# Conditioning weights as the moving operand, once-used weights as one ternary matrix, and a new order of the whole program

## The diff under test

- The first model's conditioning weights Wc are now the moving operand and the 16 conditioning columns the stationary one. The result has 16 rows; what is needed by feature is copied to memory on the chip (cond_sb) and turned by small transposes (cond_T0, cond_T1). Wc comes in four column blocks.
- wa1, wa2, wa3 and wa4 become one bf16 matrix each with the entries -1, 0 and 1: a rounding pass (GpSimd for wa1 to wa3 and for half of the blocks of wa4, ScalarE for the other half) and two VectorE passes, and one matmul for each tile in place of two. wa0 stays as two matrices.
- The second model's own weights (wi, wf, wg, wo, wm2, then wm1) are loaded after those of its conditioning, and wm1 is rounded on GpSimd in place of ScalarE.
- Small inputs come in one load in place of six; ORDER is new throughout; the first steps of the second model wait for each weight separately.

The core of the diff (the list is cut to the first lines of either side):

```diff
-load_cond0 load_x:0 load_cond1 load_qkv load_g0 load_mlp load_x:1 ada_c ada0_sq ada0_z vec2 ada0_r cond_mm0 vec3
-ln1_moments:0 ada0_q ln1_rstd:0 ln1_norm:0 xn1T:0 cond_f0 hT:0 cond_mm1 q_mm:0 cond_f1 load_g1 abs_wa0 abs_wa1 rows0_turned
-qT:0 k_mm:0 v_mm:0 rows0_copy kT:0 store_rows0 sum0 mean0 s_mm:0 tern_wa0 tern_wa1 ada0_T score_max:0 ada0_qT exp:0 ada0_mm
-ln1_moments:1 ada0_y ln1_rstd:1 ada1_z load_rows0:0 load_rows0:1 abs_wa2 row_sums:0 ada1_sq abs_wa3 ada1_r v:0 xb:0 ada1_q
-probT_mm:0 load_x:2 load_a0 load_g3 load_wm1 load_g2 probT:0 load_rows0:2 vec4 ln1_norm:1 av_mm:0 ada1_T ln1_moments:2 x2:0
-ln1_rstd:2 ada1_qT xn1T:1 ln2_moments:0 sum1 xb:1 hT:1 mean1 ln1_norm:2 ln2_rstd:0 q_mm:1 load_x:3 tern_wa2 ln2_norm:0
...
+load_cond0 load_cond2 load_cond3 load_x:0 load_cond1 load_g0 ada_c load_qkv vec2 load_wa2 cond_mm0 ln1_moments:0 cond_sb0
+ada0_sq ada0_z ln1_rstd:0 cond_mm1 ada0_r ln1_norm:0 cond_T0 ada0_q xn1T:0 cond_mm2 cond_f0 hT:0 abs_wa0 abs_wa1 cond_mm3
+k_mm:0 load_a0 load_wa3 load_x:1 sum0 mean0 tern_wa0 ada0_T round_wa1 ada0_qT abs_a0 ada0_mm kT:0 q_mm:0 rows0_copy cond_sb2
+load_a7 ada0_y load_a1 ada1_sq store_rows0 cond_sb3 qT:0 ada1_r vec3 tern_wa1 s_mm:0 abs_wa2 v_mm:0 abs_wa3 ada1_z load_a3
+ada1_q abs_a1 load_rows0:0 load_mlp load_a2 load_a8 ln1_moments:1 load_rows0:1 ada1_T cond_T1 ada1_qT abs_a3 score_max:0
+ln1_rstd:1 sum1 v:0 xb:0 mean1 ada1_mm round_wa2 load_rows0:2 exp:0 load_x:2 row_sums:0 probT_mm:0 probT:0 round_wa3 tern_wa2
...
+        feat = sb("feat", [P, 20 + 4 * NB + 14])
+        tcT = feat[:, 20:20 + 4 * NB]
+        bq, bk, b1, b2 = (feat[:, 84 + o:84 + o + w] for o, w in ((0, C), (2, C), (4, HC), (12, C)))
...
-        wc = arena1[:, 4096:4096 + 4 * O6].rearrange("p (k n) -> p k n", k=4)
-        BELOW = {"wa0": arena0[:, X3_AT:X3_AT + 256].bitcast(bf16), "wa1": arena0[:, X3_AT + 256:X3_AT + 2048].bitcast(bf16),
-                 "wa2": tern["wm2"][:, 0:7, :].rearrange("p a b -> p (a b)"),
-                 "wa3": tern["wm1"][:, :, :].rearrange("p a b -> p (a b)")[:, 4 * D:4 * D + 2 * O6]}
-        abs_junk = take(1, C * O6, bf16)
+        wc = arena1[:, 3 * O6:7 * O6].rearrange("p (k n) -> p k n", k=4)
+        BELOW = {"wa0": arena0[:, X3_AT:X3_AT + 256].bitcast(bf16)}
+        abs_junk = take(1, O6, bf16)
+        weight_junk = tern["wm1"][:, :, :].rearrange("p a b -> p (a b)")
...
+        COND_COLS = [(D, 3 * D), (0, D), (4 * D, 6 * D), (3 * D, 4 * D)]
+        COND_ROWS = [(3, 0, 0, 2 * D), (4, 0, 0, D), (3, 0, 2 * D, 2 * D), (2, D, 4 * D, D)]
+        COND_TURNED = (2, 3)
+        COND_MM = (1, 2, 4, 5)
+        COND_T = (3, 6)
+        COND_DONE = COND_MM[3]
         COND_BANKS = (6, 7, 4)
...
-        GROUPS = [("wa0", "wa1"), ("wa2", "wa3"), ("wi", "wf", "wg", "wo"), ("wm1", "wm2")]
+        PLACE = {"wa0": arena1[:, 0:512], "wa1": arena1[:, 512:4096], "wa2": arena0[:, X3_AT + 256:X3_AT + 2048],
+                 "wa3": arena1[:, 3 * O6:5 * O6], "wm1": arena1[:, O6:O6 + 4096], "wm2": arena0[:, X3_AT + 2048:X3_AT + 4096],
+                 "wi": rows[:, 0:512], "wf": rows[:, 512:1024], "wg": rows[:, 1024:1536], "wo": rows[:, 1536:2048]}
+        GROUPS = [("wa0", "wa1"), ("wa2", "wa3"), ("wi", "wf", "wg", "wo", "wm2"), ("wm1",)]
...
-        BY_DVE = ["wa1", "wm1", "a6"]
-        BY_ACT = ["wa0", "wa2", "wa3", "wi", "wf", "wg", "wo", "wm2"] + [f"a{i}" for i in range(KC4) if f"a{i}" not in BY_DVE]
+        BY_ACT = ["wa0", "wa2", "wa3", "wi", "wf", "wg", "wo", "wm2", "wm1"]
+        BY_DVE = ["wa1", "a2", "a5", "a8"]
+        A4_ACT = [f"a{i}" for i in range(KC4) if f"a{i}" not in BY_DVE]
...
-        ROUND_POOL = ["wi", "wf", "wg", "wo", "wm2"]
-        ROUND_ACT = ["wm1"]
+        ROUND_POOL = ["wa1", "wa2", "wa3", "wi", "wf", "wg", "wo", "wm2", "wm1"]
+        B_ACT = [f"b{k}" for k in range(0, KC4, 2)]
+        B_POOL = [f"b{k}" for k in range(1, KC4, 2)]
...
             def ternary(n):
                 def signs(_):
                     place, j = rounding_place(dve, n)
-                    if n[0] == "w":
-                        out, below = tern_of(n), BELOW[n]
-                    else:
-                        k = int(n[1:])
-                        out, below = wa4_ternary(k), wa4_below(k)
-                        if k >= WOVEN:
-                            dve.wait_ge(s["woven_used"], k - WOVEN + 1)
-                    ve.tensor_scalar(out, place, winv[:, j:j + 1], 0.5, ALU.mult, ALU.is_gt).then_inc(s["wclip"], 1)
-                    if n[0] == "b":
-                        dve.wait_ge(s["wtern"], len(TERNARY_ORDER) + k)
+                    out, below = tern_of(n), BELOW[n]
+                    ve.tensor_scalar(out, place, winv[:, j:j + 1], 0.5, ALU.mult, ALU.is_gt).then_inc(s["wtern"], 1)
                     ve.tensor_scalar(below, place, winv[:, j:j + 1], -0.5, ALU.mult, ALU.is_lt).then_inc(s["wtern"], 1)
-                def part(_):
-                    if n in ROUND_POOL:
-                        dve.wait_ge(s["wmagic_pool"], ROUND_POOL.index(n) + 1)
-                    else:
-                        dve.wait_ge(s["wmagic"], ROUND_ACT.index(n) + 1)
+                def clipped(_):
                     out, place, done = tern_of(n), staged(n), TERNARY_ORDER.index(n)
+                    dve.wait_ge(s["wmagic_pool"], ROUND_POOL.index(n) + 1)
                     if n == "wm1":
                         dve.wait_ge(s["rows0_stored"], 16)
-                    ve.tensor_scalar(out, place, MAGIC, 1.0, ALU.subtract, ALU.min).then_inc(s["wclip"], 1)
-                    dve.wait_ge(s["wclip"], done + 1)
+                    ve.tensor_scalar(out, place, MAGIC, 1.0, ALU.subtract, ALU.min).then_inc(s["wtern"], 1)
+                    dve.wait_ge(s["wtern"], 2 * done + 1)
                     ve.tensor_scalar(out, out, -1.0, None, ALU.max).then_inc(s["wtern"], 1)
-                return part if n in ROUND_POOL + ROUND_ACT else signs
+                return signs if n in BELOW else clipped
+            def ternary4(k):
+                def part(_):
+                    n = f"b{k}"
+                    if n in B_ACT:
+                        dve.wait_ge(s["absum4_act"], len(A4_ACT) + B_ACT.index(n) + 1)
+                    else:
+                        dve.wait_ge(s["magic4_pool"], B_POOL.index(n) + 1)
+                    if k >= WOVEN:
+                        dve.wait_ge(s["woven_used"], k - WOVEN + 1)
+                    else:
+                        dve.wait_ge(s["ada_mm"], (2, 2, 3, 4, 4)[k])
+                    out = wa4_ternary(k)
+                    ve.tensor_scalar(out, second_place(k), MAGIC, 1.0, ALU.subtract, ALU.min).then_inc(s["wtern4"], 1)
+                    dve.wait_ge(s["wtern4"], 2 * k + 1)
+                    ve.tensor_scalar(out, out, -1.0, None, ALU.max).then_inc(s["wtern4"], 1)
+                return part
...
-            def cond_mm(h):
-                def part(_):
-                    pe.wait_ge(s["feat_loaded"], 96)
-                    pe.wait_ge(s["qkv_loaded" if h else "cond_loaded"], 64 if h else 16)
-                    for m in range(3 * C * h, 3 * C * (h + 1)):
-                        for k in range(4):
-                            last = te.matmul(bank[5 - h][:, m * NB:(m + 1) * NB], wc[:, k, m * P:(m + 1) * P], tcT[:, k * NB:(k + 1) * NB],
-                                             start=k == 0, stop=k == 3)
+            def cond_mm(j):
+                def part(_):
+                    bk_, at, _, size = COND_ROWS[j]
+                    pe.wait_ge(s["feat_loaded"], 32)
+                    pe.wait_ge(slot_sems[j], 16)
+                    if j == 2:
+                        pe.wait_ge(s["cond_sb"], 1)
+                    if j == 3:
+                        pe.wait_ge(s["cond_steps"], 1)
+                    for k in range(4):
+                        last = te.matmul(bank[bk_][0:NB, at:at + size], tcT[:, k * NB:(k + 1) * NB],
+                                         wc[:, k, COND_COLS[j][0]:COND_COLS[j][1]], start=k == 0, stop=k == 3)
                     last.then_inc(s["cond_mm"], 1)
                 return part
-            def rows0_turned(_):
-                pe.wait_ge(s["cond_steps"], 2)
-                for k in range(4):
-                    src = cond[:, k, :] if k < 2 else a1bv[:, k - 2, :]
-                    last = te.transpose(bank[6][0:NB, k * P:(k + 1) * P], src, ident[:, :])
-                last.then_inc(s["cond_mm"], 1)
+            def cond_turned(h):
+                chunks = ((2, 0), (3, 1), (4, 2), (5, 3)) if h == 0 else ((6, 8), (7, 9), (8, 4), (9, 5), (10, 6), (11, 7))
+                def part(_):
+                    pe.wait_ge(s["cond_sb"], 3 if h else 1)
+                    for m, k in chunks:
+                        last = te.transpose(bank[COND_TURNED[h]][:, m * NB:(m + 1) * NB], cond_rows[:, k * P:(k + 1) * P], ident[0:NB, 0:NB])
+                    last.then_inc(s["cond_mm"], 1)
+                return part
...
                     for k in range(K // P):
```

(91 more changed lines are left out.)

488 lines of the change are left out of this document (255 added, 233 removed).

## The computation

```python
cond = jnp.concatenate([t, c], axis=-1) @ Wc + bc
a1, g1, be1, a2, g2, be2 = jnp.split(cond[:, None, :], 6, axis=-1)
h = _layernorm(x, ln1_g, ln1_b) * (1.0 + g1) + be1
...
x = x + a1 * attn
h = _layernorm(x, ln2_g, ln2_b) * (1.0 + g2) + be2
h = jax.nn.gelu(h @ W1 + b1, approximate=False)
h = jax.nn.gelu(h @ W2 + b2, approximate=False)
x = x + a2 * h
```

```python
def _weight_quant(w):
    scale = 1.0 / jnp.clip(jnp.mean(jnp.abs(w)), 1e-05)
    return jnp.clip(jnp.round(w * scale), -1, 1) / scale
...
h = _bitlinear(cc, wa0, na0)
h = _hgrn_mlp(h, wa1, na1, wa2, na2)
h = _bitlinear(h, wa3, na3, ba3)
h = _rmsnorm(h, wr, 1e-06)
params = _bitlinear(h, wa4, na4, ba4)
s_msa, sc_msa, g_msa, s_mlp, sc_mlp, g_mlp = jnp.split(params, 6, axis=1)
mx = _layernorm(x) * (1 + sc_msa[:, None, :]) + s_msa[:, None, :]
...
```

## The kernel as it stood

| what | before |
|---|---|
| time, median of 3 runs (lowest to highest) | 778.1 us (772.68 to 779.45) |
| span of the profiled execution | 771.0 us |
| TensorE matmul (PE) busy | 650.5 us, 84% |
| VectorE (DVE) busy | 584.7 us, 76% |
| ScalarE (ACT) busy | 556.5 us, 72% |
| GpSimd (POOL) busy | 433.2 us, 56% |
| mean granted TensorE clock | 0.931 |
| chain that ended last: share of PE | 67% |

### Profiler output for the unedited kernel

The page is one execution under the profiler, slowest core; times in us unless marked ns, Lnnn a source line. Parts: engine busy times, 40 slices in busy tenths (PEclk is TensorE's granted clock), DMA queues, the critical chain, the costliest instruction groups (busy, mean ns, idle before and its releaser), DMA issues.

```text
span 771.0 us, 12750 instructions
## 1 busy us (share of the span) xinstructions
PE 650.5 (84%) x3682; PEld 511.3 (66%) x3709; DVE 584.7 (76%) x1429; ACT 556.5 (72%) x1200; POOL 433.2 (56%) x646
## 2 busy tenths in 40 slices
PE   4959788996865999999999999999999999865352
PEld 4937656574643787878888888878788886633121
DVE  1378476953669788989898888889898888886643
ACT  1137778137567699999999999999999988765330
POOL 1022231004559577686868696776868595765723
PEclk9979999998987899999999999999999999985776
DMA  8648028520001010110201010201202001000000
GB/s 280 274 167 343 5 80 322 189 88 35 18 18 55 28 56 28 56 61 23 83 28 56 28 56 28 56 28 55 62 24 68 34 23 34 22 35 1 34 14 14
DMA packets 19476, 56.18 MB, mean 73 GB/s; under 512 B 2976, under 2 KB 3808, under 8 KB 18640
## 3 DMA queue, kind: packets, MB, share of 16 engines
q1 hardware_dynamic: 19120, 54.85, 20.1%
q10 hardware_dynamic: 288, 0.52, 0.2%
HBM read 51.03 MB, written 4.33 MB: 72 GB/s over the span
## 4 chain that ended last, share of the span: by engine, by line
PE 67%; DVE 8%; issue 8%; ACT 7%; POOL 7%; DMA 2%; SPq 0%; POOLq 0%; ACTq 0%; DVEq 0%
PE bank L1502 16%; PE bank L1554 13%; PE bank L1563 12%; PE bank L1495 8%; PE bank L1482 5%; PE bank L1638 4%; PE bank L1693 3%; PE bank L1474 2%; POOL arena L701 2%; DVE arena L1161 2%; PE bank L1653 2%; POOL arena L734 2%; ACT arena L764 1%; PE bank L1744 1%; PE bank L1745 1%
## 5 line engine op out<-in xcount | busy, mean ns | idle before, releaser
L1554 PE MATMUL bank<-arena,w 128*128 128x256 f32 x512 | 124.5, 389 | 0.9 <-ACT arena L852 0.6
L1563 PE MATMUL bank<-arena,w 128*128 128x256 f32 x512 | 116.8, 381 | 3.7 <-ACT arena L852 3.7
L1554 PEld LDWEIGHTS bank<-arena,w 128*128 128x128 f32 x512 | 96.9, 194 | 18.4 <-issue 1.7
L1563 PEld LDWEIGHTS bank<-arena,w 128*128 128x128 f32 x512 | 95.0, 190 | 16.6 <-ACT arena L852 4.6
L701 POOL TENSOR_TENSOR arena<-arena,rows 128x512 f32<-128x512 f32 x48 | 60.8, 1268 | 48.4 <-DVE arena L1022 48.2
L1482 PE MATMUL bank<-ident,arena 128*128 128x128 f32 x448 | 68.8, 287 | 14.5 <-ACT arena L835 3.3
L734 POOL TENSOR_TENSOR arena<-arena,rows 128x1024 f32<-128x1024 f32 x32 | 75.3, 2355 | 7.2 <-ACT arena L934 7.2
L661 POOL TENSOR_TENSOR ln_ve<-ln_mv,eps_ln 128x2 f32<-128x2 f32 x32 | 6.3, 197 | 126.3 <-DVE ln_mv L1004 126.3
L1638 PE MATMUL bank<-tern_wm,arena 128*128 128x512 bf16 x229 | 64.3, 383 | 15.0 <-DVE arena L1212 9.3
L1482 PEld LDWEIGHTS bank<-ident,arena 128*128 128x128 f32 x448 | 53.0, 147 | 29.4 <-DVE arena L1161 9.2
L1502 PE MATMUL bank<-arena 128*128 128x256 f32 x256 | 65.0, 399 | 4.8 <-ACT arena L845 4.8
(11 more groups left out here) (203 smaller groups left out, 1685.0 us busy)
## 6 DMA issues: line engine op xcount, KB each, us to landing
arena<-wa_dram SPq DMA_DIRECT2D x17, 768.0 KB, 6.9
arena<-rows_d SPq DMA_DIRECT2D x32, 384.0 KB, 3.5
arena<-x_dram SPq DMA_DIRECT2D x16, 256.0 KB, 2.8
arena<-rows_d SPq DMA_DIRECT2D x16, 256.0 KB, 3.6
out_dram<-arena SPq DMA_DIRECT2D x16, 256.0 KB, 2.1
arena<-Wc_dram SPq DMA_DIRECT2D x2, 1536.0 KB, 9.2
w<-W_dram SPq DMA_DIRECT2D x2, 1024.0 KB, 17.6
arena<-wm_dram SPq DMA_DIRECT2D x1, 2048.0 KB, 11.1
```

Of the source, the lines that this page charges most:

```text
L1554: last = te.matmul(bank[3 - q % 2][:, m * S:(m + 1) * S], w1[:, k, (2 * q + m) * P:(2 * q + m + 1) * P], h2T[:, k, :], start=k == 0, stop= ...
L1563: last = te.matmul(bank[3][:, c * S:(c + 1) * S], w2[:, k, c * P:(c + 1) * P], g[:, k, :], start=k == 0, stop=k == HC - 1)
```

## On the chip

Run time went down by 3.2%.

| | before | after |
|---|---|---|
| time, median | 776.4 us (4 runs, 772.68 to 779.45) | 751.4 us (4 runs, 745.33 to 752.71) |
| ratio after/before | | 0.9675, 95% interval 0.962 to 0.9731 |
| span of the profiled execution | 771.0 us | 748.7 us |
| TensorE busy | 650.5 us | 630.7 us |
| TensorE idle (span less busy) | 120.5 us | 118.0 us |

The account below looks back on a forecast made before the run. The prediction took TensorE to bound the kernel where nothing is starting or ending. From 778 us it took 31 us of matmul time and 5 us of idle time, giving 742 us, 726 to 760 in 8 of 10 cases.

Parts of the forecast that it names:

- TensorE bounds the kernel: Whole kernel: TensorE busy 357.6 of 360 us from 260 to 620 us; matmul time removed before should move everything behind forward.
- 31 us of matmul time removed: Before the steady part: 10 us from conditioning, 13.9 from wa4's second matrix, about 7 from those of wa1 to wa3.
- the price of the second matrices: Layers wa1 to wa4: wa4's second matrix 13.9 us; 21 matmuls of wa1 to wa3 at 385 ns, about 7 us.
- the 10 that were forecast: First model's conditioning: 20.7 us before, 9.1 us with weights moving plus about 1 us of turns, 10 us less.
- the price of 381 ns for 256 columns: First model's conditioning with weights moving: 6144 fp32 columns at this price, 9.1 us.
- 5 us less idle time in the head: Program start: smaller first conditioning block lets matmuls start before 11.5 us; with separate weight waits, 5 us less idle.
- the change acts on the first 260 us alone: Program start: the change was taken to act on the first 260 us, with all 31 us removed ahead of the steady part.
- The drain left as it was: After 620 us, where the last batches drain: order of steps much the same, so no change was counted.
- The slower rival: Before the second model's start: GpSimd roundings, 25 and 11 us, all delay it, giving 783 us; slower had chance 0.04.

## Review

### Why the prediction was right, and where its sum was off

The main cause of the measured 25 us: the start of the program, up to the end of the first model's fifth batch, is 32.8 us shorter (262.6 us in place of 295.4), with TensorE busy for 21.9 us less, because it has less to do there, and idle for 10.9 us less, which goes with the new order, loads and passes of the other engines together; but the new order of the steady part then gives 14.8 us back, and the drain takes 4.3 less.

**TensorE bounds the kernel, so matmul time removed in the first 260 us moves the end: right, and how much of it arrives depends on what waits beside it.** With 57 matmuls put back into the changed kernel, as zeros, some 11 us, it took 760.9 us in place of 751.4; with the conditioning done twice, 9.7 us more on TensorE, 760.0. With the work taken out of the old kernel instead (no second matmuls, no second VectorE pass for wa4, half the conditioning) it took 756.1 us in place of 775.3. Without the second matmuls alone it gained only 5.6 us, since VectorE's two passes for each block of the last conditioning weight, 1.86 us a block, then set the pace.

**31 us of matmul time removed: the size was wrong; TensorE's busy time fell by 21.9 us up to the fifth batch, and by 19.8 in all (650.5 to 630.7).** The step that failed is the price of the second matrices, 385 ns for each matmul, 21 us in all. That is how long a record lasts. In a row, matmuls of 512 columns start every 0.215 us (in both kernels' timelines), so 57 of them, most of that width, are some 11 us. The Trainium skill, "TensorE: Matmul & The Clock Gate", sections "Single matmul latency" and "Back-to-back issue gap", gives both figures by its formulas at the higher clock, 379 ns for one matmul of 512 columns and 215.8 ns for the isolated gap from one to the next; the trace agrees with both, and only the second is a price. The 131 ns that this last section of the Trainium skill gives for a sustained stream of such matmuls is not what this case shows: 0.215 us, and the measurement decides. The conditioning fell from 20.7 to 13.6 us, 7 us and not the 10 that were forecast: the price of 381 ns for 256 columns, for 6144 columns in all, took a record for a matmul. Each fp32 matmul has two records (48 matmuls and 96 records in the old conditioning). With 512 columns moving a record follows the one before after 0.43 us, and in the first block even after 0.85 us.

**5 us less idle time in the head: too small.** TensorE idles 10.9 us less before the fifth batch's end. The first matmul starts 4.2 us earlier, as was forecast (at 7.3 us, 11.5 before), but most of the gain lies later: from the first model's fourth batch to its fifth, where the second model starts beside it, TensorE idles 5.6 us in place of 15.1. That does not hang on the work: with the 57 matmuls and a second pass of the conditioning put back, the changed kernel idles 5.7 us there and still reaches the fifth batch's end at 278.7 us, 16.7 before the old one; the old kernel without the work idles 14.9 us there. The conditioning's result is stored at 131.2 us in place of 165.3. Which share the order, the loads and the passes on VectorE and GpSimd each have in this (VectorE's two passes on a block of the last weight start 1.47 us apart at their fastest, where they took 1.86) was not separated.

**What the prediction left out is the step that failed most: that the change acts on the first 260 us alone.** The steady part, the eleven batches from the fifth to the last, is ordered anew too, and it got slower, 36.4 us a batch in place of 35.1. The changed kernel with the old order from the fifth batch on took 740.7 us; the old kernel with the new order from there took 792.2 us in place of 774.6. In both directions the steady part followed the order: 387.8 and 404.3 us, against 385.9 before and 400.7 after. TensorE's idle time in that part rose from 8.7 to 19.9 us, and its waits for VectorE from 2.0 to 10.8; with the old order put back these were 2.0 again. Which steps of the new list cost this was not tested.

Two things on VectorE go with the slow order and vanish with the old one. Its modulation instructions, whose operands both lie in SBUF, last 654 and 550 ns on average in place of 547 and 478, and the scaling of the MLP's activations, one SBUF operand, 797 in place of 751: 8.8 us in all over the eleven batches (27.0 + 22.4 + 16.6 less 22.3 + 19.3 + 15.6). And VectorE waits 6.7 us for rows that are loaded late; before it waited for none there. A multiply of the same kind with an operand in PSUM stays at 738 and 737 ns. The trace shows what holds the modulation up: 9 of its 88 instructions take 0.80 to 2.66 us, the others keep to about 0.48, and each of the 9 ends 0.28 us after a GpSimd instruction that was running beside it. The Trainium skill, "SBUF — State Buffer", section "Who interferes with whom", says that a VectorE instruction with two SBUF inputs contends with a GpSimd instruction that reads SBUF, because its second input comes through a read port that both share. The trace agrees; for the scaling, with one such input, this rule says nothing. That these 8.8 us and the waits for rows are what slows the batches is not shown: VectorE's busy time in that part fell by 1.5 us in all, and neither was removed alone in a run.

**The drain left as it was: nearly.** It went from 89.7 to 85.4 us (85.6 us when the old code had the new order, 90.5 when the new code had the old one). The granted clock there was 0.67 and 0.66 with the old order, 0.77 and 0.75 with the new. But the three kernels with the new order and work put back had 0.68 there, and took 87.6 to 88.4 us: the order alone is worth 1 to 3 us, and the rest goes with the clock of those two executions, whose rise no run explains.

**The slower rival, 36 us of GpSimd rounding on the way to the second model: did not come.** The rounding pieces took even longer than priced (839 ns on average, not 692, and 38.6 us for 47 of them), but the second model's first step came at 139.6 us in place of 171.1 all the same.

So 742 us was 9 us too low: with the steady part as before, the changed kernel measures 740.7. The total of the head, 36 us forecast and 32.8 measured, came near by luck, through two errors of opposite sign: 9.1 us too much for matmul time (31 against 21.9) and 5.9 too little for idle time (5 against 10.9).

### What to carry to other kernels

Price a matmul in a stream by the distance from one start to the next, read in the timeline, not by the mean of its record: here 0.215 us against 0.38. When a change brings a new order for the whole program, cut both traces at the same steps and compare stretch by stretch, since a gain at the start can hide a loss in each later batch; here the two can be had apart, and the old order behind the new head gave 740.7 us in place of 751.4. And before counting removed work as time gained, look for the engine that sets the pace next: here removing half of the matmuls of a stage left VectorE's passes, and half the gain. And look behind an average that moved: here it was 9 of 88 instructions, each held up by one GpSimd instruction.

### What the runs showed of the hardware that was not expected

The first matmuls ran at half the later rate, and the clock row of the profile does not show it. In the kernel with the conditioning done twice, TensorE has done nothing for 7.3 us and then does 32 records of the same shape in a row. The starts of their weight loads (timeline of the weight loads; start us, us):

```profile
9.03 0.15 PEld L1759 LDWEIGHTS bank<-arena,feat 128*16 128x16 f32 x1 [0.71 <-issue]
9.88 0.15 PEld L1759 LDWEIGHTS bank<-arena,feat 128*16 128x16 f32 x1 [0.71 <-issue]
10.73 0.15 PEld L1759 LDWEIGHTS bank<-arena,feat 128*16 128x16 f32 x1 [0.71 <-issue]
...
13.09 0.10 PEld L1759 LDWEIGHTS bank<-arena,feat 128*16 128x16 f32 x1 [0.33 <-issue]
13.52 0.10 PEld L1759 LDWEIGHTS bank<-arena,feat 128*16 128x16 f32 x1 [0.33 <-issue]
13.95 0.10 PEld L1759 LDWEIGHTS bank<-arena,feat 128*16 128x16 f32 x1 [0.33 <-issue]
```

0.85 us from one to the next, and 0.43 from 12.2 us on, with the same operands; the windows of the same run give a granted clock of 1.00 in both stretches:

```profile
7.00:10.50 3.50, 3.13 (x4) 0.57 (x5) 0.00 (x0) 0.00 (x0) 0.00 (x0) 1.00 1.06 368
10.50:14.00 3.50, 3.50 (x8) 0.73 (x7) 1.65 (x7) 0.00 (x0) 0.53 (x3) 1.00 1.14 399
14.00:20.00 6.00, 6.00 (x23) 1.99 (x21) 1.23 (x7) 1.97 (x5) 1.40 (x4) 1.00 0.99 402
```

A factor of two is that between the two levels, 1.2 and 2.4 GHz, but the row says 1.00 throughout, so that the clock is behind it is argued here, not shown; for the cost, the spacing is what to trust. The DMA engines are full in all three stretches, so they don't tell the slow one from the fast. In the changed kernel the whole first block of the conditioning, 6.3 us for 8 records, fell into the slow stretch. It is the one that the first batch waits for, so the smaller first block bought less than its columns suggest. The kernel before does not show such a start: after 11.5 us without work its first 48 records, of 16 moving columns, took 10.39 us and the next 48 took 10.26.

Also unexpected: in the old conditioning, with 16 columns moving, the weights set the pace (48 records in 10.39 us, 0.216 us each, while a weight load of 128x128 fp32 lasted 0.29 to 0.34 us), no less than for 256 columns moving (8 records of the projections in 1.73 us).
